# A depthwise 7x7 stage on 32x32 sections of TensorE, with fp32 weights, row-first x1 and the seven-column sum split between GpSimd and VectorE

### Which function is being tuned?

```python
def _L1_conv_ref(x, w_avg, b_avg, w_max, b_max, w_mix, gamma, beta):
    x_avg = x.mean(axis=(2, 3)); x_max = x.max(axis=(2, 3))
    x_w = gelu(x_avg @ w_avg.T + b_avg + x_max @ w_max.T + b_max, approximate=False)
    xr = (x_w[:, :, None] * w_mix[None]).reshape(b, c, 7, 7)
    Gx = sqrt(sum(xr * xr, axis=(2, 3), keepdims=True))
    Nx = Gx / (Gx.mean(axis=1, keepdims=True) + 1e-6)
    kern = gamma[None] * (xr * Nx) + beta[None]       # one 7x7 kernel per image and channel
    return depthwise_conv(x, kern, padding=3)

x1 = x + _L0_conv_ref(_gn(x), ...)
out = x1 + _L1_conv_ref(_gn(x1), ...)
```

### What was edited?

16-channel supergroups, sixteen sections.

The 7x7 stage now works in 24 supergroups of 16 channels. A section of the array is 32 rows by 32 columns: 32 input rows (a window) give 26 output rows. A unit is four channels times four windows (rows 0 to 103), held on the four partition quarters; a fifth unit of each supergroup takes the last 24 rows of all 16 channels. For each of the seven column shifts, sixteen 32x26 fp32 weights are multiplied with 512 columns each, one for each pair of window r and channel c; the windows write to four PSUM banks, the channels to four partition quarters. Sixteen products with a selection matrix add x1, and sixteen with beta times a band add the box sum. The weights come ready from DRAM as banded tables, and the splitting in fp16 pieces is gone. The seven-column sum is made by GpSimd (pairs, fours) and VectorE (six, seven). x1 in DRAM is row, channel, image, column, and its store is three transfers with 512-byte pieces. The output goes out in 16 transfers a unit.

```diff
-FOLD = -(-P // K7)
-BAND = FOLD * K7
+XP = W + 2 * PAD
 CG = 4
-NCG = C // CG
-XP = W + 2 * PAD
-MIN_W = 1e-30
-MIN_S = 1e-12
-W_TOP = 1024.0
-S_TOP = 64.0
-assert S_TOP * (GN_SIZE * HW) ** 0.5 < 65504
+WIN_Y = 32
+OUT_Y = WIN_Y - K7 + 1
+NY = P // WIN_Y
+LAST_Y = NY * OUT_Y
+LAST_WIN = H - LAST_Y + PAD
+SG = CG * NY
+NSG = C // SG
+UNITS = NY + 1
+assert LAST_Y + OUT_Y >= H > LAST_Y
...
-        x1_dram = nc.dram_tensor("x1_scratch", (B, C, HW), F32, kind="Internal").ap()
+        x1_dram = nc.dram_tensor("x1_scratch", (H, C, B, W), F32, kind="Internal").ap()
...
+        toep, o = carve(o, 2, NY, CG, K7, OUT_Y)
+        boxw, o = carve(o, 2, SG, OUT_Y)
+        xw, o = carve(o, UNITS, CG * B, W)
+        y, o = carve(o, 2, CG * B, XP)
+        s2, o = carve(o, 2, CG * B, XP)
+        s4, o = carve(o, 2, CG * B, XP)
+        og, o = carve(o, 2, NY, B, W)
...
-        x1r = x1_dram.rearrange("b (g p) n -> b p g n", p=P)
-        x1y = x1_dram.rearrange("b c (y w) -> y b c w", w=W)
-        outy = out.rearrange("b c y w -> y b c w")
+        x1r = x1_dram.rearrange("y (g p) b w -> b p g y w", p=P)
+        x1y = x1_dram.rearrange("y c b w -> y (c b w)")
...
-                        sp.dma_start(x1b[:, :, bass.ds(k * (4 * TILE) + s * TILE, TILE)], x2[:, s]).then_inc(x1_stored[s], 16)
+                        for g in range(G):
+                            sp.dma_start(x1b[:, g, bass.ds(k * (4 * ROWS_T) + s * ROWS_T, ROWS_T), :],
+                                         x2[:, s, g].rearrange("p (y w) -> p y w", w=W)).then_inc(x1_stored[s], 16)
...
+            def load_toep(m, par):
+                for r in range(NY):
+                    sp.dma_start(toep[WIN_Y * r:WIN_Y * (r + 1), par].rearrange("p q c k j -> p q (c k j)"),
+                                 toep_in[bass.ds(m * NY, NY)].rearrange("q i n -> i q n")).then_inc(toep_in_sem[par], 16)
+
+            def load_window(m, k):
+                for r in range(NY):
+                    if k < NY:
+                        lo, n, first = max(0, PAD - OUT_Y * r), WIN_Y, m * SG + CG * k
+                        row = OUT_Y * r - PAD + lo
+                    else:
+                        lo, n, first = 0, LAST_WIN, m * SG + CG * r
+                        row = LAST_Y - PAD
+                    sp.dma_start(xw[WIN_Y * r + lo:WIN_Y * r + n, k].rearrange("p a w -> p (a w)"), x1y[row:row + n - lo, bass.ds(first * (B * W), CG * B * W)]
+                                 ).then_inc(xw_in[k], 16)
+
+            def store(m, k, s):
+                for c in range(CG):
+                    for b in range(B):
+                        if k < NY:
+                            n = OUT_Y
+                            dst = out[b, bass.ds(m * SG + (CG * k + c), 1), 0:LAST_Y].rearrange("a (r j) w -> (a j) r w", r=NY)
+                        else:
+                            n = H - LAST_Y
+                            dst = out[b, bass.ds(m * SG, SG), LAST_Y:H].rearrange("(r c) j w -> c j r w", c=CG)[c]
+                        sp.dma_start(dst, og[WIN_Y * c:WIN_Y * c + n, s, :, b, :]).then_inc(og_stored[s], 16)
+
+            load_toep(0, 0)
+            sp.wait_ge(pads_zero, 1)
+            for k in range(UNITS):
+                load_window(0, k)
+
+            def units(m, par, half, last):
+                if not last:
+
+                    sp.wait_ge(rest_done, m * UNITS + 2)
+                    sp.sem_inc(passed, 1)
+                    load_toep(m + 1, 1 - par)
+                for k in range(UNITS):
+                    if not last:
+
+                        sp.wait_ge(rest_done, m * UNITS + (k + 3))
+                        sp.sem_inc(passed, 1)
+                        load_window(m + 1, k)
+                    sp.wait_ge(summed, m * UNITS + (k + 2))
+                    sp.sem_inc(passed, 1)
+                    store(m, k, (par * UNITS + k) % 2)
+
+            supergroups(sp, units, True)
...
+            pool.wait_ge(batch_done, B)
+            nc.gpsimd.memset(xw, 0.0).then_inc(pads_zero, 1)
+            nc.gpsimd.memset(y, 0.0).then_inc(pads_zero, 1)
+
+            def units(m, par, half, last):
+                for k in range(UNITS):
+                    s = (par * UNITS + k) % 2
+                    n = CG * B * XP
+                    flat = [t[:, s].rearrange("p a x -> p (a x)") for t in (y, s2, s4)]
+
+                    pool.wait_ge(yw_ready, m * UNITS + (k + 1))
+                    pool.sem_inc(passed, 1)
+                    nc.gpsimd.tensor_tensor(flat[1][:, 0:n - 1], flat[0][:, 0:n - 1], flat[0][:, 1:n], ALU.add).then_inc(pair_ready, 1)
+                    pool.wait_ge(pair_ready, m * UNITS + (k + 1))
+                    pool.sem_inc(passed, 1)
+                    nc.gpsimd.tensor_tensor(flat[2][:, 0:n - 3], flat[1][:, 0:n - 3], flat[1][:, 2:n - 1], ALU.add).then_inc(quad_ready, 1)
+
+            supergroups(pool, units)
...
-            for t in range(0, 6 * K7, 2):
-                act.wait_ge(wf_ready, t + 1)
-                A(wf_out(t), wf_in(t), ACT.Copy).then_inc(wf_even, 1)
-            act.wait_ge(chb_set, 4 * G + 2)
-            act.wait_ge(wf_even, 3 * K7 + 1)
-            act.sem_inc(l1_ready, 1)
...
+            def units(m, par, half, last):
+                for k in range(UNITS):
+                    s = (par * UNITS + k) % 2
+
+                    act.wait_ge(xw_in[k], m * (16 * NY) + 16 * NY)
+                    act.wait_ge(rest_done, m * UNITS + (k + 1))
+                    act.sem_inc(passed, 1)
                     for c in range(CG):
-                        K = k * (2 * CG) + (CG * s + c)
-                        if c == 0:
-                            act.wait_ge(xg_in[s], k * (16 * B) + 16 * B)
-
-                        act.wait_ge(box_ready, K + 1)
-                        act.wait_ge(conv_ready, K + 1)
-                        act.sem_inc(passed, 1)
                         for b in range(B):
-                            ins = A(zfull[:, c % 2, b], xg[:, s, b, c, :], ACT.Identity,
-                                    bias=chb[:, 3, bass.ds(K, 1), b], scale=chb[:, 2, bass.ds(K, 1), b])
-                        ins.then_inc(zfull_ready, 1)
-                        for b in range(B):
-                            A(ypad[:, c % 2, b, PAD:PAD + W], xg[:, s, b, c, :], ACT.Identity,
-                              bias=chb[:, 1, bass.ds(K, 1), b], scale=chb[:, 0, bass.ds(K, 1), b])
-                        act.wait_ge(zfull_ready, K + 1)
-                        A(zhi[:, c % 2, :, PAD:PAD + W], zfull[:, c % 2], ACT.Copy).then_inc(yz_ready, 1)
+                            if k < NY:
+                                scale, bias = (chb[:, v, bass.ds(m * SG + (CG * k + c), 1), b] for v in range(2))
+                            else:
+                                scale, bias = (chl[:, v, bass.ds(m, 1), c, b] for v in range(2))
+                            ins = A(y[:, s, B * c + b, PAD:PAD + W], xw[:, k, B * c + b, :], ACT.Identity, bias=bias, scale=scale)
+                    ins.then_inc(yw_ready, 1)
+
+            supergroups(act, units)
...
-            for t in range(6 * K7):
-                r, q = t // 6, t % 6
-
-                pe.wait_ge(wf_odd if t % 2 else wf_even, t // 2 + 1)
-                for v in range(2):
-                    ins = mm(ps[:, 2 * (t % 2) + v, 0:64 * K7], selk16[0:K7, r, :],
-                             wky16[0:K7, v, 64 * K7 * q:64 * K7 * (q + 1)], start=True, stop=True)
-                ins.then_inc(wf_ready, 1)
...
+            def windows(src, shift):
+                return lambda r, c: src[WIN_Y * r:WIN_Y * (r + 1), B * c:B * (c + 1), shift:shift + W]
+
+            def accumulate(bank, weights, moving, start, stop):
+                for r in range(NY):
                     for c in range(CG):
-                        K = k * (2 * CG) + (CG * s + c)
-                        pe.wait_ge(yz_ready, K + 1)
-                        pe.wait_ge(toep_ready, K + 1)
-
-                        pe.wait_ge(og_ready, K + 1)
-                        res = ps[:, c % 2, :].rearrange("p (b w) -> p b w", b=B)
-                        for plane in range(2 * K7):
-                            kx = plane % K7
-                            mm(res, toep[:, c % 2, plane, 0:P], zhi[:, c % 2, :, kx:kx + W], start=(plane == 0), stop=False)
-                        pe.wait_ge(zlo_ready, K + 1)
-                        for kx in range(K7):
-                            mm(res, toep[:, c % 2, kx, 0:P], zlo[:, c % 2, :, kx:kx + W], start=False, stop=False)
-
-                        pe.wait_ge(box_ready, K + 3)
-                        mm(res, band[:, 0:P], box[:, c % 2], start=False, stop=True).then_inc(conv_ready, 1)
+                        ins = mm(ps[WIN_Y * c:WIN_Y * c + OUT_Y, bank + r, :].rearrange("p (b w) -> p b w", b=B),
+                                 weights(r, c), moving(r, c), start=start, stop=stop)
+                return ins
+
+            def units(m, par, half, last):
```

(203 more changed lines are left out.)

135 lines of the change are left out of this document (19 added, 116 removed).

### What does the profiler show before the change?

How to read it: one execution, slowest core, us unless ns; L and a number is a source line. 1 busy time by engine, 2 the same in 40 slices (tenths; PEclk the granted TensorE clock), 3 DMA queues, 4 the chain that set the end, 5 groups by cost and what they waited for, 6 DMA issues and landing times.

```text
span 8616.9 us, 125207 instructions
## 1 busy us (share of the span) xinstructions
PE 7693.9 (89%) x35840; PEld 3979.5 (46%) x35840; DVE 7906.0 (92%) x8369; ACT 5650.6 (66%) x9499; POOL 3931.0 (46%) x1549
## 2 busy tenths in 40 slices
PE   4998989899989797989979799897977999999999
PEld 2555544445555444545544455454433444444444
DVE  5999997899999797999979799999778999999999
ACT  2777774377777445877754487776446666666666
POOL 3888880088888106888840488886000000000000
PEclk7999999899999898999989899998978999999999
DMA  4111107711111591111129311111632333333333
GB/s 156 46 45 42 47 31 253 232 41 45 44 44 40 170 299 51 45 44 44 44 88 310 114 47 44 44 44 58 208 120 68 97 97 97 97 97 96 96 95 93
DMA packets 656276, 813.56 MB, mean 94 GB/s; under 512 B 25038, under 2 KB 420302, under 8 KB 654293
## 3 DMA queue, kind: packets, MB, share of 16 engines
q1 hardware_dynamic: 655964, 810.11, 28.7%
HBM read 508.02 MB, written 301.99 MB: 94 GB/s over the span
## 4 chain that ended last, share of the span: by engine, by line
issue 42%; PE 35%; DVE 18%; ACT 3%; POOL 1%; DVEq 1%; ACTq 0%; DMA 0%; SPq 0%; POOLq 0%
PE ps L1211 14%; DVE ps L1306 13%; PE ps L1214 7%; PE ps L989 4%; PE ps L1217 4%; PE ps L1115 3%; DVE arena L1306 2%; PE ps L1002 1%; PE ps L1009 1%; ACT arena L910 1%; DVE var L1282 1%; DVE arena L1425 1%; DVE arena L1431 1%; ACT ps L739 1%; DVE arena L1438 1%
## 5 line engine op out<-in xcount | busy, mean ns | idle before, releaser
L1306 DVE SCALAR_TENSOR_TENSOR ps<-arena,dw,ps 128x1024 f32<-128x1024 f32 (+1 forms) x3136 | 3802.8, 1275 | 206.6 <-ACT ps L739 189.9
L989 PE MATMUL ps<-arena 128*128 128x512 f32 x6912 | 3183.8, 601 | 65.1 <-ACT arena L728 51.0
L644 POOL TENSOR_TENSOR arena<-arena 128x1024 f32<-128x1024 f32 (+1 forms) x1024 | 2405.7, 2349 | 634.4 <-ACT arena L750 577.8
L989 PEld LDWEIGHTS ps<-arena 128*128 128x128 f32 x6912 | 1262.4, 193 | 1333.0 <-issue 1226.7
L1211 PE MATMUL ps<-arena 128*128 128x512 f16 x5376 | 1232.7, 380 | 14.2 <-ACT arena L933 14.2
L615 POOL TENSOR_TENSOR arena<-arena 128x1536 f32<-128x1536 f32 x128 | 440.4, 3442 | 1390.2 <-ACT arena L709 1390.2
L926 ACT ACTIVATE arena<-arena 128x128 f32<-128x128 f32 x1536 | 633.7, 483 | 661.7 <-issue 649.8
L1115 PE MATMUL ps<-arena 128*128 128x512 f32 x2304 | 1050.5, 602 | 5.5 <-ACT arena L861 5.5
L728 ACT ACTIVATE arena<-ps,bias_u 128x512 f32<-128x512 f32 x1152 | 780.9, 678 | 365.7 <-PE ps L989 365.3
L750 ACT ACTIVATE arena<-arena,dw 128x1024 f32<-128x1024 f32 (+1 forms) x768 | 872.5, 1137 | 156.9 <-POOL arena L644 156.8
L1211 PEld LDWEIGHTS ps<-arena 128*128 128x128 f16 x5376 | 521.8, 97 | 790.2 <-issue 221.8
(11 more groups left out here) (178 smaller groups left out, 8940.2 us busy)
## 6 DMA issues: line engine op xcount, KB each, us to landing
arena<-in_x SPq DMA_DIRECT2D x224, 768.0 KB, 5.5
arena<-in_x SPq DMA_DIRECT2D x64, 1536.0 KB, 6.5
arena<-v_scratch SPq DMA_DIRECT2D x128, 768.0 KB, 6.3
x_scratch<-arena SPq DMA_DIRECT2D x128, 768.0 KB, 4.5
arena<-x_scratch SPq DMA_DIRECT2D x384, 256.0 KB, 4.1
out<-arena SPq DMA_DIRECT2D x384, 256.0 KB, 3.0
v_scratch<-arena SPq DMA_DIRECT2D x180, 512.0 KB, 2.6
arena<-in_x SPq DMA_DIRECT2D x12, 2048.0 KB, 7.2
```

The lines of the kernel that those rows point to most:

```text
L644: nc.gpsimd.tensor_tensor(acc, acc, part, ALU.add).then_inc(pool_step, 1)
L989: ins = mm(ps[:, 4 + t % 2, :], wc[:, k, P * m:P * (m + 1)], xin[:, odd, k, TILE * j:TILE * (j + 1)], start=(k == 0), stop=(k == G - 1))
L1306: V.scalar_tensor_tensor(out=dst if last else acc, in0=ubuf[:, m, r0 + dy:r1 + dy, dx:dx + W], scalar=dw[:, m, 3 * dy + dx:3 * dy + dx + 1 ...
```

### How fast was the old version?

| what | value |
|---|---|
| time, median of 3 | 8619.66 us (8617.69 to 8622.05) |
| the profiled execution's own time, its span | 8618.68 us, 8616.9 us |
| busy PE, DVE, ACT, POOL | 7693.9, 7906.0, 5650.6, 3931.0 us |
| output stage of an image (1500 to 1600 us) | PE 97.38, DVE 97.22 us busy of 100; DMA share 0.95, 312 GB/s |
| setup (6480 to 6500 us) | DVE 15.89, ACT 15.94 us busy of 20 |
| 7x7 stage (6530 to 8617 us) | PE 2080.45, DVE 2008.75, ACT 1419.46 us busy of 2087; DMA share 0.35, 96 GB/s |

### What was expected?

The prediction took the padded image's two-buffer loop as the limit, 12.1 us a unit: 8620 - 2087 (old stage) - 100 (setup) + 1452 (120 units) + 20 (fill) + 40 (x1 stores) = 7945 us; predicted 7950, range 7820 to 8180 us.

### Did it help?

Run time went down by 2.5%.

The changed kernel takes 8404.17 us (median of four, 8401.22 to 8407.9) against 8620.46 us: ratio 0.975, 95% interval 0.9733 to 0.9767. It is 216 us faster, where 670 us were forecast, and lies above the forecast range of 7820 to 8180 us.

A forecast was written before the change was run, and what follows sets the result against it.

The forecast's parts named there:

- the padded image's loop: 7x7 stage: two image buffers, unit u waits for u-2; 24.2 us for two units, 12.1 a unit, taken as the limit.
- TensorE's product: 7x7 stage: an fp32 product of 512 columns takes 0.43 us, so nine rounds take 3.9 us a unit if sections overlap.
- The sixteen sections: 7x7 stage on TensorE: the sixteen small products of a round run side by side, 9 x 0.43 = 3.9 us a unit.
- The way to the other side: 7x7 stage: row sections don't overlap or the clock stays at half; up to 10,200 us in all; slower had chance 0.06.
- The half clock: 7x7 stage: sparsely busy TensorE may run at half clock; without overlap, 31 us a unit and 3700 us for the stage.
- The VectorE adds: 7x7 stage, box sum: two VectorE adds at about 1.1 ns an element, 4.8 us together in the loop.
- The setup: Before the 7x7 stage: 42 evictions go, 152 us of work on two engines in turn, saving about 100 us.
- The penalty for 512-byte stores of x1: Attention output stage, DMA engines 95% busy: storing x1 in 512-byte instead of 2 KB pieces costs an estimated 40 us.
- the forecast sum of 7945: Whole kernel: 8620 - 2087 - 100 + 1452 + 20 + 40 = 7945 us, predicted as 7950 us.

### Why the forecast direction was right and the size wrong

The forecast was 7950 us with a range of 7820 to 8180; the kernel took 8404 us.

**Main cause: one DMA engine carries a whole load.** In four units of five the first of the four windows loads 29 rows of 8 KB in one transfer, and in the trace those 29 pieces (a piece is one DMA packet, here one row) run one after another, as on one DMA engine of the sixteen: for 42% of the time exactly one 8 KB piece was in flight, and there are stretches in which the DMA share stood at 0.06. SyncE issues the output stores behind it in the same queue; they landed late, and in 279 of 1200 us VectorE waited for a landing before it could overwrite its output tile. With the same load cut in 13 and 16 rows the kernel took 8084 us instead of 8404, and this wait vanished. Cut in two by columns, with 29 rows still in each half, it took 8435 us. With GpSimd's adds cut down (133 of 2143 elements) and the load left alone it took 8400 us. So 320 of the 454 us between forecast and measurement hang on the row count of one transfer.

By the rule in the Trainium skill ("DMA: Bandwidth & Descriptors", section "Why a DMA increments its semaphore by 16 and not by 1"), 29 rows get one engine, being prime, and 13 and 16 rows get 13 and 16; the kernel as it was, the row cut and the column cut agree.

**The step that failed: the sum went round the wrong loop.** A unit is four channels in four windows, and the stage has 120. The forecast took the padded image's loop (ScalarE's activations, two GpSimd adds, two VectorE adds, a round of box products) as the limit, at 12.1 us a unit. It held no term for the transfers of the 7x7 stage at all. The loop that set the pace was the output tile's: VectorE's sum, sixteen stores on SyncE, their landing, VectorE's next write two units later. A unit took 16.5 us, and 120 of them 1983 us where 1472 were forecast.

An estimate of the missing term, from the lengths of the pieces in the trace: in a unit with a 29-row load that one engine carries these 29 pieces and a share of two of each of the other three loads, 35 times 0.314 us, which is 11.0 us. If the stores, of 26 rows, are spread over thirteen engines, it also carries 128 of their 512-byte pieces at 0.030 us on the mean, 3.8 us more. That is about 15 us, above the 12.1 us of the forecast's loop; the 29 pieces alone, at 9.1 us, would have looked harmless.

**TensorE's product was taken at half its price.** The forecast read 0.43 us for an fp32 product of 512 columns from eight products in 3.60 us. Those eight are records of the trace, and each fp32 product leaves two: the 144 products of a unit stand in the trace as 288 records (34560 in 120 units). So a product takes 0.86 us and nine rounds 7.7 us, not 3.9; a whole unit took 9.76 us of TensorE (the first line of the next fence). That left TensorE close to the limit. With the 29-row load cut by rows it was busy 965 of 1200 us and VectorE waited 210 us for it; with only three of the seven shifts computed as well, the kernel took 7982 us instead of 8084. In the changed kernel as it was, VectorE waited only 16 of 1200 us for TensorE's convolution, so this hardly counted.

**The sixteen sections do overlap, as forecast.** With the load cut by rows, timeline of TensorE (PE the products, PEld the weight loads):

```profile
7033.22 9.76 PE L1217 MATMUL ps<-arena 32*26 32x512 f32 x288 [0.63 <-issue]
...
7034.94 7.11 PEld L1217 LDWEIGHTS ps<-arena 32*26 32x26 f32 x223 [0.31 <-issue]
```

223 records in 7.11 us are 32 ns each. Records of 512 columns on the whole array started 429 ns apart in the kernel before, so by this estimate some 13 of 16 sections are at work. The way to the other side that the forecast named, row sections that don't overlap, did not come about. The half clock did in part: the stage ran at a mean granted clock of 0.82. TensorE had nothing to do for 5.05 us before 7498.25; the granted clock was 0.50 from 7495 to 7497, still 0.50 in the microsecond from 7500, with TensorE at work again, and 1.00 from 7502. Before, with TensorE busy for 2080 of 2087 us, it was 1.00.

**The VectorE adds were under-sized, and it did not matter yet.** The forecast gave 2.4 us to each; the first took 2.84 on the mean and the second 4.65. GpSimd's and VectorE's adds, all with both inputs in SBUF, take turns: alone they take 3.76 and 2.39 us, and when they meet, each ends about one such duration after the other's end. Yet cutting down GpSimd's adds changed nothing by itself (8400 us), and with the load cut by rows only 45 us (8039 against 8084). The Trainium skill, page "SBUF — State Buffer", section "SBUF: two separate sides", states that a VectorE operation with two SBUF inputs and a GpSimd operation that reads SBUF exclude each other for a whole instruction; the ends and starts in this trace agree.

**The setup was right.** Without its 42 evictions it was forecast to lose 100 us; the 7x7 stage starts 104 us earlier, and the setup itself is 106 us shorter.

**The penalty for 512-byte stores of x1 was not there.** The forecast put 40 us on storing x1 in 512-byte pieces; the last of the four output stages ended 2 us later. The DMA share in one of them went from 0.95 to 0.98, and VectorE and TensorE stayed at 97% busy.

**What is left open.** With the load cut by rows the kernel is 139 us above the forecast sum of 7945, though the output stages cost 38 less than in it. Four shifts fewer gave 102 us and GpSimd's adds cut down 45, and once those adds were gone VectorE waited 207 of 1200 us for the stores; how TensorE, the adds and the stores share the rest was not separated. Fewer stores a unit, or stores whose row count lets all engines take part, were not tried.

### What carries over to other kernels?

When a change moves data in new shapes, look at each transfer's outermost count before its bytes: an image border that trims a window of 32 rows to 29 put 232 KB on one DMA engine and cost 320 us, and two transfers of 13 and 16 rows gave that back. A mean DMA share of one half says little; look for stretches where it stands at one sixteenth, and for an engine that waits for a landing. Count also what else must pass through that engine. And when pricing products from a timeline, check how many records one product leaves.

### What did the runs show of the hardware?

- In the changed kernel one DMA engine moved 8 KB pieces back to back, 314 ns each when the others were quiet; the pieces averaged 491 ns over the whole 7x7 stage, crowded stretches included.
- A backlog holds up the issuer too: SyncE's sixteen store issues took 7.66 us in one unit and 13.85 us in another, behind the load of 29 rows. With that load cut by rows they took 7.85 to 9.51 us in four units in a row.
- An fp32 product leaves two records in the trace: 768 for the 384 box products of the kernel before, 288 for the 144 products of a unit after it.
- GpSimd and VectorE adds in SBUF ran in turns: 5.7 us instead of 2.39 for VectorE, and 5.68 instead of 3.76 for GpSimd.
